# Four attention layers over a graph: the chunk loop written out, and the residual and bias loaded elsewhere

## What was changed

All chunks are written out in place of the loops, so that semaphore targets are constants, and the increments of `chunks_begun`, which nothing waits for, go. The weighting is told by a constant `WEIGH = 2`: its instructions have the same shape, number and places. The residual is loaded when the sums of chunk 9 are made, into the half of `rows` that chunk 10 does not use, and in the "elu" layer, which has no residual, not at all. The bias is loaded at a layer's opening into a tile of its own. On SyncE the wait for both stands at the end of the layer's block.

```diff
+REST_AT = CHUNK * COLS
+WEIGH = 2
...
 def each_chunk(engine, body):
-    with engine.Fori(0, CHUNKS // 2) as i:
-        for half in range(2):
-            body(i * 2 + half, i, half)
-    body(CHUNKS - 1, CHUNKS // 2, 0)
+    for k in range(CHUNKS):
+        body(k, k // 2, k % 2)
...
@@ finish
-            x = flat[:, 0:WINDOWS * FEAT].rearrange("p (w f) -> p w f", f=FEAT)
-            t = flat[:, WINDOWS * FEAT:2 * WINDOWS * FEAT].rearrange("p (w f) -> p w f", f=FEAT)
-            bias = sb("bias", [P, FEAT])
+            t = flat[:, 0:WINDOWS * FEAT].rearrange("p (w f) -> p w f", f=FEAT)
+            x = flat[:, REST_AT:REST_AT + WINDOWS * FEAT].rearrange("p (w f) -> p w f", f=FEAT)
+            bias = g["bias"]
...
-            if kind != "relations":
-                sp.dma_start(bias[:, :], d[bias_name].rearrange("(a f) -> a f", a=1).to_broadcast([P, FEAT]))\
-                    .then_inc(x_in, 16)
...
-                v.wait_ge(x_in, 16)
...
@@ attention_edges, SyncE
         def residual(sp):
             sp.wait_ge(sum_made, (CHUNKS - 1) * CHUNK + AHEAD)
-            sp.dma_start(rows.rearrange("p a t f -> p (a t f)")[:, 0:WINDOWS * FEAT].rearrange("p (w f) -> p w f", f=FEAT),
-                         rest.rearrange("(w p) f -> p w f", p=P)).then_inc(residual_in, 16)
-            sp.wait_ge(residual_in, 16)
+            sp.dma_start(rows.rearrange("p a t f -> p (a t f)")[:, REST_AT:REST_AT + WINDOWS * FEAT]
+                         .rearrange("p (w f) -> p w f", f=FEAT), rest.rearrange("(w p) f -> p w f", p=P)).then_inc(residual_in, 16)
...
+            sp.dma_start(g["bias"][:, :], d[bias_name].rearrange("(a f) -> a f", a=1).to_broadcast([P, FEAT]))\
+                .then_inc(bias_in, 16)
...
-                sp.sem_inc(chunks_begun, 1)
...
-            with sp.Fori(0, CHUNKS // 2 - 1) as i:
-                for half in range(2):
-                    chunk(i * 2 + half, half)
-            for k in range(CHUNKS - 3, CHUNKS):
+            for k in range(CHUNKS):
+                if is_last(k) and kind != "elu":
+                    residual(sp)
                 chunk(k, k % 2)
-            residual(sp)
+            sp.wait_ge(bias_in, 16)
+            if kind != "elu":
+                sp.wait_ge(residual_in, 16)
...
@@ attention_edges, TensorE (and such increments on ScalarE and VectorE)
                     for j in range(STEP):
-                        if j % 2 == 0:
-                            pe.wait_ge(weighted, turn * 2 + (j // 2 + 1))
-                            pe.sem_inc(chunks_begun, 1)
+                        if j % WEIGH == 0:
+                            pe.wait_ge(weighted, (turn * STEP + j) // WEIGH + 1)
...
@@ attention_edges, VectorE
-                        if t < TURNS - 1 and j % 2 == 0:
-                            weigh(t + 1, j // 2)
+                        if t < TURNS - 1 and j % WEIGH == 0:
+                            weigh((t + 1) * STEP + j)
```

More of the change, by code:

```diff
@@ L1071, in own_edges, with finish @@
     s.settled(v)
-def finish(nc, tag, cst, kind, heads, d, dram, g, rows, acc, nt, x_to, bias_name, out, following):
+def finish(nc, tag, cst, kind, heads, d, dram, g, rows, acc, nt, x_to, out, following):
     D = FEAT // heads
@@ L1098, in finish @@
         ps = [ctx.enter_context(nc.psum_tensor(f"{tag}_fin_ps{i}", [P, 512], F32)) for i in range(4)]
-        x_in = sem("x_in")
         vec = sem("vec")
@@ L1330, in _, with attention_edges @@
                 own_edges(v, s, nt, own)
-def attention_edges(nc, tag, cst, kind, heads, d, dram, g, rows, acc, nt, rest):
+def attention_edges(nc, tag, cst, kind, heads, d, dram, g, rows, acc, nt, rest, bias_name):
     D = FEAT // heads
@@ L1421, in attention_edges @@
         residual_in = sem("residual_in")
+        bias_in = sem("bias_in")
         terms_done = sem("terms_done")
@@ L1426, in attention_edges @@
         sum_taken = sem("sum_taken")
-        chunks_begun = sem("chunks_begun")
         AHEAD = 2 * CHUNK
         block = ctx.enter_context(nc.Block())
-        is_last = lambda k: isinstance(k, int) and k == CHUNKS - 1
+        is_last = lambda k: k == CHUNKS - 1
         def residual(sp):
             sp.wait_ge(sum_made, (CHUNKS - 1) * CHUNK + AHEAD)
-            sp.dma_start(rows.rearrange("p a t f -> p (a t f)")[:, 0:WINDOWS * FEAT].rearrange("p (w f) -> p w f", f=FEAT),
-                         rest.rearrange("(w p) f -> p w f", p=P)).then_inc(residual_in, 16)
-            sp.wait_ge(residual_in, 16)
+            sp.dma_start(rows.rearrange("p a t f -> p (a t f)")[:, REST_AT:REST_AT + WINDOWS * FEAT]
+                         .rearrange("p (w f) -> p w f", f=FEAT), rest.rearrange("(w p) f -> p w f", p=P)).then_inc(residual_in, 16)
         @block.sync
@@ L1492, in turn_summed @@
                 sp.wait_ge(sum_made, turn * STEP + (STEP + AHEAD))
-                sp.sem_inc(chunks_begun, 1)
                 if not is_last(k) or t < TURNS - RING:
                     load_hot(turn + RING, t % RING)
-                if not with_attr and not is_last(k) and (not (isinstance(k, int) and k == CHUNKS - 2) or t < TURNS - RING):
+                if not with_attr and not is_last(k) and (k < CHUNKS - 2 or t < TURNS - RING):
                     load_turn(turn + (TURNS + RING), t % RING)
@@ L1502, in chunk @@
                         destinations_used(k, t)
-                if not isinstance(k, int) or k < CHUNKS - 2:
+                if k < CHUNKS - 2:
                     sp.wait_ge(top_ready, k + 1)
-                    sp.sem_inc(chunks_begun, 1)
                     load_breaks(k + 2, half)
@@ L1664, in convert @@
                 act.wait_ge(turn_in[t % RING], (k * 2 + (t // RING + 1)) * 16)
-                act.sem_inc(chunks_begun, 1)
                 act.wait_ge(dst_done, turn * 2 + 2)
@@ L1721, in edge_logits @@
                 v.wait_ge(part_made, turn + 1)
-                v.sem_inc(chunks_begun, 1)
                 for b in range(2):
                     v.wait_ge(enc_out, turn * 2 + (b + 3))
-                    v.sem_inc(chunks_begun, 1)
                     v.wait_ge(dst_done, turn * 2 + (b + 5))
@@ L1840, in chunk, with weigh @@
                 v.wait_ge(weights_made, k * 2 + 1)
[L1842 to L1847, removed]
+                def weigh(at):
+                    messages = rows[:, half, at:at + WEIGH, 0:FEAT].rearrange("p t (h d) -> p t h d", h=heads)
+                    weights = weight_ps[:, at * heads:(at + WEIGH) * heads].rearrange("p (t h) -> p t h", h=heads)
+                    v.tensor_tensor(messages, messages, weights.unsqueeze(3).to_broadcast([P, WEIGH, heads, D]), ALU.mult)\
                         .then_inc(weighted, 1)
-                weigh(0, 0)
-                weigh(0, 1)
+                for at in range(0, STEP, WEIGH):
+                    weigh(at)
                 for t in range(TURNS):
@@ L1925, in build @@
             acc = sbr("rel_acc", [P, WINDOWS, FEAT])
-            finish(nc, "fin0", cst, "relations", 1, d, dram, g, (sums_f, sums_b), acc, nt, dram["x1"], None, None,
+            finish(nc, "fin0", cst, "relations", 1, d, dram, g, (sums_f, sums_b), acc, nt, dram["x1"], None,
                    following(0))
@@ L1931, in build @@
         g["last"] = sb("last", [P, TILES])
+        g["bias"] = sb("bias", [P, FEAT])
         scan_tables(nc, 'scan', cst, dram, g)
@@ L1935, in build @@
         for n, (kind, heads, rest, x_to, w, a_src, a_dst, bias) in enumerate(plan):
-            attention_edges(nc, f'att{n}', cst, kind, heads, d, dram, g, rows, acc, nt, dram[rest])
+            attention_edges(nc, f'att{n}', cst, kind, heads, d, dram, g, rows, acc, nt, dram[rest], bias)
             then = following(n + 1)
-            finish(nc, f'fin{n + 1}', cst, kind, heads, d, dram, g, rows, acc, nt, dram[x_to], bias,
+            finish(nc, f'fin{n + 1}', cst, kind, heads, d, dram, g, rows, acc, nt, dram[x_to],
                    None if then else out, then)
```

## What the kernel has to compute

```python
def _L3_gnn_ref(x, edge_index, W, a_src, a_dst, bias):
    ...
    h = (x @ W.T).reshape(N, H, F)
    src, dst = (edge_index[0], edge_index[1])
    h_src = h[src]
    h_dst = h[dst]
    alpha = jnp.einsum('ehf,hf->eh', h_src, a_src) + jnp.einsum('ehf,hf->eh', h_dst, a_dst)
    alpha = jnp.where(alpha >= 0, alpha, 0.2 * alpha)
    seg_max = jax.ops.segment_max(alpha, dst, num_segments=N)
    exp_a = jnp.exp(alpha - seg_max[dst])
    seg_sum = jax.ops.segment_sum(exp_a, dst, num_segments=N)
    alpha = exp_a / jnp.maximum(seg_sum[dst], 1e-10)
    msgs = h_src * alpha[:, :, None]
    agg = jax.ops.segment_sum(msgs, dst, num_segments=N)
    return agg.reshape(N, H * F) + bias
...
x = _layernorm(x + _L0_gnn_ref(...), axis=-1)
x = _layernorm(x + _L1_gnn_ref(...), axis=-1)
x = _layernorm(x + _L2_gnn_ref(...), axis=-1)
x = _layernorm(x + _L3_gnn_ref(...), axis=-1)
return x
```

## The kernel as it stood

| what | value |
|---|---|
| time, median of 3 runs | 5184.89 us (5184.78 to 5186.82) |
| profiled execution, its own time | 5185.9 us |
| its span | 5184.1 us |
| TensorE busy (matmul) | 3259.4 us, 63% |
| VectorE busy | 3455.1 us, 67% |
| ScalarE busy | 833.7 us, 16% |
| GpSimd busy | 2613.7 us, 50% |
| L1652, 3520 matmuls of the sums | 1137.6 us busy, 452 ns each |
| L1862, 1760 additions into acc | 752.0 us busy, 427 ns each |
| L1847, 880 weightings | 595.8 us busy, 681 ns each |
| residual load, 4 times 3200 KB | 11.9 us from issue to landing |

### One profiled run, no edit

The page is one execution under the profiler, slowest core; times in us unless marked ns, Lnnn a source line. Parts: engine busy times, 40 slices in busy tenths (PEclk is TensorE's granted clock), DMA queues, the critical chain, the costliest instruction groups (busy, mean ns, idle before and its releaser), DMA issues. The chain is left out here.

```text
span 5184.1 us, 70691 instructions
## 1 busy us (share of the span) xinstructions
PE 3259.4 (63%) x12578; PEld 1977.2 (38%) x12579; DVE 3455.1 (67%) x7328; ACT 833.7 (16%) x1749; POOL 2613.7 (50%) x2668
## 2 busy tenths in 40 slices
PE   7999899986666456666665356554456553355552
PEld 2444455554444334444443233333233332233331
DVE  6688666665555567777766477777467777466776
ACT  2222000006656322121211100001000001100000
POOL 4000477767777173534320377760677730677740
PEclk9999999998888678888877678777778776677876
DMA  5322466566666353434331356662556641565651
GB/s 176 138 100 93 164 206 201 194 188 197 197 195 188 104 165 102 130 99 124 106 87 58 124 171 188 177 169 67 181 171 184 184 118 62 162 174 172 178 138 61
DMA packets 420829, 763.45 MB, mean 147 GB/s; under 512 B 81730, under 2 KB 238981, under 8 KB 420393
## 3 DMA queue, kind: packets, MB, share of 16 engines
q0 software_dynamic: 127872, 354.77, 26.0%
q1 hardware_dynamic: 278036, 353.09, 20.7%
q10 hardware_dynamic: 14610, 52.65, 2.5%
HBM read 579.89 MB, written 180.29 MB: 147 GB/s over the span
## 5 line engine op out<-in xcount | busy, mean ns | idle before, releaser
L706 POOL DMA_INDIRECT rows<-dram_nodes,src_idx x1760 | 1702.6, 967 | 1605.4 <-POOLq L1078 648.6
L1652 PE MATMUL att_sum_ps<-rows,att_onehot 128*128 128x265 f32 (+1 forms) x3520 | 1137.6, 452 | 140.1 <-DVE rows L1847 139.3
L1862 DVE TENSOR_TENSOR acc<-acc,att_sum_ps 128x265 f32 (+1 forms) x1760 | 752.0, 427 | 316.7 <-PE att_sum_ps L1652 187.8
L1652 PEld LDWEIGHTS att_sum_ps<-rows,att_onehot 128*128 128x128 f32 x3520 | 613.5, 209 | 362.8 <-issue 158.9
L874 POOL DMA_INDIRECT fwd_rows<-dram_rel_table_f,fwd_idx x440 | 433.4, 985 | 598.2 <-ACTq L745 464.4
L1847 DVE TENSOR_TENSOR rows<-rows,att_weight_ps 128x512 f32<-128x512 f32 x880 | 595.8, 681 | 13.2 <-ACT att_weight_ps L1693 10.7
L874 POOL DMA_INDIRECT bwd_rows<-dram_rel_table_b,bwd_idx x440 | 418.6, 951 | 147.9 <-issue 124.6
L1533 PE MATMUL att_sum_ps<-att_nt_part,att_hot_t 128*128 x1320 | 237.7, 185 | 351.9 <-issue 202.1
L922 PE MATMUL bwd_sum_ps<-bwd_rows,bwd_onehot 128*128 128x257 f32 x880 | 300.6, 501 | 200.4 <-DMA bwd_rows<-dram_rel_table_b,bwd_idx 175.2
L320 PE MATMUL group_out_ps<-group_w_f,rel_xt 128*128 128x512 f32 x800 | 373.4, 598 | 0.0
L895 PE MATMUL fwd_out_ps<-w_b,rel_xt 128*128 128x512 f32 x800 | 363.7, 598 | 14.2 <-DVE fwd_rows L977 14.2
(11 more groups left out here) (279 smaller groups left out, 4117.1 us busy)
## 6 DMA issues: line engine op xcount, KB each, us to landing
att_onehot<-dram_hot SPq DMA_DIRECT2D x440, 256.0 KB
att_hot_t<-dram_hot_t SPq DMA_DIRECT2D x440, 128.0 KB
dram_rel_table_f<-rel_stage ACTq DMA_DIRECT2D x100, 512.0 KB, 2.6
dram_rel_table_b<-rel_stage SPq DMA_DIRECT2D x100, 512.0 KB
dram_hot<-bwd_hot SPq DMA_DIRECT2D x110, 256.0 KB
rows<-dram_nodes,src_idx POOLq DMA_INDIRECT x1760
dram_hot_t<-bwd_hot_t SPq DMA_DIRECT2D x110, 128.0 KB
rows<-dram_x SPq DMA_DIRECT2D x4, 3200.0 KB, 11.9
```

What stands on the lines that cost most here:

```text
L706: gp.indirect_dma_start(out=rows[:, k % 2, t * STEP + j, 0:width], out_offset=None, in_=table, in_offset=bass.IndirectOffsetOnAxis(ap=idx[ ...
L1652: pe.matmul(sum_ps[j][:, 0:width], onehot[:, t % RING, j, :], rows[:, half, t * STEP + j, 0:width], start=True, stop=True).then_inc(sum_ma ...
L1862: v.tensor_tensor(a, a, sum_ps[j][:, 0:width], ALU.add).then_inc(sum_taken, 1)
```

## Timing with the edit

The kernel after takes 5005.2 us (median of 4 runs, 5002.96 to 5006.52), the one before 5184.84 us beside it.

What follows compares the result with a forecast made beforehand. VectorE was taken to bound the kernel, with a serial chain and forty additions in each of 44 chunks. Savings of 52 + 57 + 32 + 15 + 12 less 33 us gave 135 us less: 5050 us, range 5008 to 5095.

Steps and rivals of the forecast that it cites:

- The last chunk is already written out, and shows the rest: Chunk 10 taken as sample of the new code: its serial chain takes 18.2 us, the looped one 18.9.
- The stand at the layers' ends: VectorE's waits for residual and bias, 30.0 + 28.2 us over four layers; 1.5 us left per barrier, 52 us saved.
- The jumps back: Twelve loop jumps in three layers cost 44.1 us, four more in the edge layer about 3.4 each: 57 us saved.
- The 13 us added for the edge layer: Edge layer's share of the jump saving: four more jumps back of about 3.4 us each.
- The additions: Written out, one follows another after 0.64 us, in the loop 0.57: about 0.8 us a chunk, 33 us added.
- The serial chain: VectorE's chain in each chunk, answered by TensorE: 0.8 us less in 40 chunks, 32 us saved.
- The edge layer's logits: Logits in the layer with edge attributes: about 15 us saved.
- The start into the additions: TensorE's start into each chunk's additions: 0.3 us a chunk, 12 us saved.
- The 0.3 us a chunk: Saving claimed per chunk for TensorE's start into the additions, 12 us in all.
- The strongest way to the other side: Straight code fetched while gathers load the queues: 0.4 us more in 440 turns, 176 us, time 5226; chance of slower 0.04.

## Review

### Why the direction was right and the time too high

The forecast was 5050 us and a gain of 135; measured were 5005.2 and 179.6. The main cause of the outcome has three parts of like size. The largest is the 65 to 76 us that the deleted increments of a semaphore had cost: with them alone put back the kernel took 5080.76 us. The loop's going is worth 54.6 us (the kernel before with only its loop on TensorE, ScalarE and VectorE gone took 5132.01 us beside 5186.57), and the earlier residual and bias 54.8 us (alone 5131.79 us).

Each attention layer goes through 11 chunks. In a chunk VectorE runs a serial chain in which TensorE answers it, then starts into forty additions; the layer with edge attributes computes its logits ahead of that. The step that failed is this: the prediction took chunk 10, which was already written out behind the loop, as a sample of the new code ("The last chunk is already written out, and shows the rest"), and so gave the deleted increments no price. Chunk 10 still had them. Its comparison with a looped chunk could show the loop's share alone. The three terms that stood for this, chain, logits and start, were 32, 15 and 12 us, 59 in all. They measured 44.3, 20.4 and 36.0, 100.7 in all, and that is 41.7 of the 45 us by which the forecast gain fell short. In the same three the loop's share was 49.2 us (26.1, 5.6 and 17.5, from the kernel with the increments put back) and the increments' 51.5.

Point by point:

- The stand at the layers' ends was to give 52 us and gave 54.1. VectorE waited 58.2 us there, for transfers that could have started earlier; about 1.03 us a layer stays for the barrier. What the transfer of the residual costs the last chunk is small: with residual and bias moved alone at most 1.7 us, and in the kernel after one wait of 0.87 us for a gather in the layer "self" that stands beside the transfer.
- The jumps back were to give 57 us (44.1 and 13.6 make 57.7). In the three layers whose chunks open on VectorE they gave 45.1 us, what the trace had shown as gaps. The 13 us added for the edge layer did not come: without the loop and with the increments its gaps were 69.9 us, before 69.3. There VectorE waits for ScalarE anyway: its gaps at a jump were 7.04 to 7.15 us and the others 6.19 to 7.25. The further 10.0 us that the gaps of this layer lost are the increments'. A branch instruction itself took VectorE 55 to 80 ns in the kernel before, and the gaps at the jumps 3.2 to 4.6 us. The Trainium skill, page "Advanced Engine Details and Errata", section "Control Flow Timing", gives a branch that is always taken about 51 ns and a compare-and-branch about 108. The gaps here are far longer than either, so for a jump over a body this long the measurement decides. A packet of the instruction queue starts 1.93 to 2.01 us ahead of the first instruction behind each of these 12 gaps, which points at a fetch of code.
- The additions were to lose 33 us by their longer distance (0.64 us instead of 0.57) and lost 29.0.
- The serial chain was to give 32 us and gave 44.3. With the increments back it was 895.4 us, 26.1 below before, somewhat under what the comparison gave (chunks 8 and 9 of the last layer average 19.1 us and chunk 10 took 18.2, which is 0.9 us and not 0.8; the edge layer's chunks differ by 0.4 to 0.5 only). The further 18.2 us are the increments'. The edge layer's logits were to give 15 us and gave 20.4, of which 14.8 are the increments'.
- The start into the additions was to give 12 us and gave 36.0. It was too small twice. 17.5 us came with the loop's going and 18.5 with the increments. The 0.3 us a chunk is what the edge layer shows (2.67 us in the loop, 2.36 in chunk 10), where no terms of the next chunk stand ahead of the first matmul. In the three other layers five waits with an increment each stand in a row there: 4.3 us before, 3.7 without the loop, 3.19 after, in the last layer.

An increment behind a wait makes the wait an instruction of its own, where it could ride on the matmul without it. That adds about 0.1 us to the reply (the waits for two replies were 26.3 us with and 22.3 without, over 44 times), and all of it counts where the next engine stands and waits. Where TensorE has time to spare, inside the turns of sums, the increments of four places made the additions only 2.1 us longer in 440 turns. The Trainium skill, page "Perfetto Trace Analysis", section "Sequencer-only Instruction", has the sequencer wait, execute, push the update and only then turn to the next instruction; by that rule such an increment holds up the matmul behind it, and these runs agree.

The strongest way to the other side, that straight code would have to be fetched at 0.4 us a turn, did not happen. The additions grew by 29.0 us in all. Their growth lies between additions that follow each other (33.3 us in chunks 0 to 9), where a wait of its own now stands, and no gap stands ahead of a chunk's first instruction.

### What to carry to other kernels

Where two engines answer each other in turn, count every instruction between a wait and the work behind it, increments that nothing waits for above all: here about 0.1 us each on such a path, and next to nothing where the engine had slack. When a piece of the old code is read as a sample of the new, check that it lacks all that the change deletes, not only the loop. A transfer that a stage needs at its opening is moved to the first place where its memory is free, and a jump is priced by the gap it leaves on the engine that sets the pace, for another engine's wait may hide it.

### What the runs showed that was not expected

- Written-out waits are not faster everywhere: two additions that follow each other are 0.64 us apart with constant targets and 0.57 in the loop. With the loop gone and the increments kept, the loss was 33.1 us over 44 chunks (1418.9 less 1385.8), about a third of the 93.7 us that the loop's going gave in the other stretches (44.5 + 26.1 + 17.5 + 5.6). The trace shows why: written out, the wait for the addition before is an instruction of its own in front of all 1760 additions, and before the change in front of 360.
- A hardware loop of one pass ran in every stretch like code without a loop, additions 0.64 us apart included, and its register arithmetic was gone as well.
- Twenty-one places with increments, of about 0.1 us each where they count, cost more (65 to 76 us) than the loop (54.6 us) or the four late transfers of 3200 KB with their biases (54.8 us).
